# The scaling of the four outputs by the root moves from VectorE to ScalarE

## What was changed

ScalarE scales the four output banks by the root into four buffers (`o_tmp`), the first two after its silu of chunk 1, the others in chunk 2. VectorE multiplies each buffer by the gate and adds it to x, all four between its evictions of chunk 2. `yn_done`, on which TensorE waits, now comes from ScalarE. `sq` shrinks from four buffers to two.

```diff
-            o_tmp = [sb(f"o_tmp{i}", [P, D], F32) for i in range(2)]
+            o_tmp = [sb(f"o_tmp{i}", [P, D], F32) for i in range(NT)]
...
+                def scaled(t, a):                                   # ScalarE
+                    act.wait_ge(rrms_done, t + 1)
+                    fence(act)
+                    act.activation(o_tmp[a][:], ps_y[a][:], ACT.Copy, scale=rrms[:, a:a + 1]).then_inc(yn_done, 1)
...
                 def window(span, n, j, reused, ending=None):        # ScalarE
                     evict(span, n, j, 0, 0, reused)
                     evict(span, n, j, 0, 1, reused)
                     if j:
                         high(n, j - 1, reused)
+                    if ending is not None and j == 2:
+                        scaled(ending, 2)
                     evict(span, n, j, 1, 0, reused)
+                    if ending is not None and j == 2:
+                        scaled(ending, 3)
...
                     silu(n, j)
+                    if ending is not None and j == 1:
+                        for a in range(2):
+                            scaled(ending, a)
...
-                def scaled(t, b, a):                                # VectorE
-                    dve.wait_ge(rrms_done, t + 1)
+                def gate_output(t, b, a):
+                    dve.wait_ge(yn_done, NT * t + a + 1)
                     dve.wait_ge(gb_loaded, (b + 1) * DMA)
-                    if a >= 2:
-                        dve.wait_ge(o_done, NT * t + a - 1)
                     fence(dve)
-                    dve.scalar_tensor_tensor(out=o_tmp[a % 2][:], in0=ps_y[a][:], scalar=rrms[:, a:a + 1], in1=gate_of[GB][:],
-                                             op0=ALU.mult, op1=ALU.mult).then_inc(yn_done, 1)
+                    dve.tensor_tensor(o_tmp[a][:], o_tmp[a][:], gate_of[GB][:], ALU.mult).then_inc(o_gated, 1)
...
                     if finishing:                                   # VectorE, chunk 2
-                        scaled(ending[0], ending[2], 2)
+                        gate_output(ending[0], ending[2], 0)
                     evict(span, n, j, 0, 3)
                     if finishing:
-                        scaled(ending[0], ending[2], 3)
+                        output(ending[0], ending[1], 0)
+                        gate_output(ending[0], ending[2], 1)
...
                     evict(span, n, j, 1, 2)
                     if finishing:
-                        output(ending[0], ending[1], 2)
+                        output(ending[0], ending[1], 1)
+                        gate_output(ending[0], ending[2], 2)
...
                     evict(span, n, j, 1, 3)
...
                     if finishing:
+                        output(ending[0], ending[1], 2)
+                        gate_output(ending[0], ending[2], 3)
                         output(ending[0], ending[1], 3)
...
-                    if ending is not None and j == 1:
-                        t, i, b = ending
-                        for a in range(2):
-                            scaled(t, b, a)
-                        for a in range(2):
-                            output(t, i, a)
```

More of the change, by code:

```diff
@@ L1453, in adaln_block @@
             act_part = [sb(f"act_part{s}", [P, 3, TOK], F32R) for s in range(2)]
-            sq = [sb(f"sq{i}", [P, D], BF16) for i in range(4)]
+            sq = [sb(f"sq{i}", [P, D], BF16) for i in range(2)]
             ss = sb("ss", [P, NT], F32)
@@ L1482, in adaln_block @@
             yn_done = sem("yn_done")
+            o_gated = sem("o_gated")
             o_done = sem("o_done")
@@ L1862, in closing @@
                         square(t, a)
+                    for a in range(NT):
+                        scaled(t, a)
                 bodies(act, opening, steady, closing)
@@ L1939, in mean_square @@
                                              op0=ALU.mult, op1=ALU.add).then_inc(meansq_done, 1)
-                def scaled(t, b, a):
-                    dve.wait_ge(rrms_done, t + 1)
+                def gate_output(t, b, a):
+                    dve.wait_ge(yn_done, NT * t + a + 1)
                     dve.wait_ge(gb_loaded, (b + 1) * DMA)
-                    if a >= 2:
-                        dve.wait_ge(o_done, NT * t + a - 1)
                     fence(dve)
-                    dve.scalar_tensor_tensor(out=o_tmp[a % 2][:], in0=ps_y[a][:], scalar=rrms[:, a:a + 1], in1=gate_of[GB][:],
-                                             op0=ALU.mult, op1=ALU.mult).then_inc(yn_done, 1)
+                    dve.tensor_tensor(o_tmp[a][:], o_tmp[a][:], gate_of[GB][:], ALU.mult).then_inc(o_gated, 1)
                 def output(t, i, a):
-                    dve.wait_ge(yn_done, NT * t + a + 1)
+                    dve.wait_ge(o_gated, NT * t + a + 1)
                     fence(dve)
-                    dve.tensor_tensor(x1[i][:, a, :], x1[i][:, a, :], o_tmp[a % 2][:], ALU.add).then_inc(o_done, 1)
+                    dve.tensor_tensor(x1[i][:, a, :], x1[i][:, a, :], o_tmp[a][:], ALU.add).then_inc(o_done, 1)
                 def window(span, n, j, following=None, ending=None):
@@ L2027, in closing @@
                     for a in range(NT):
-                        scaled(t, b, a)
+                        gate_output(t, b, a)
                         output(t, i, a)
```

## The program it belongs to

```python
h = _layernorm(x, axis=-1) * (1 + cb) + sb
gate_up = einsum('bsh,oh->bso', h, w_gu)          # 4 x 1024 tokens, 512 wide, 2 x 1408 out
h = silu(gate) * up
y = einsum('bsi,hi->bsh', h, w_down)              # back to 512 wide
rms = sqrt(mean(y * y, axis=-1) + EPS)
return x + gb * (y / rms)
```

## Where the time went without the edit

| what | value |
|---|---|
| median of three runs | 1825.29 us (1824.48 to 1829.52) |
| the profiled execution: its time, its span | 1825.74 us, 1824.0 us |
| TensorE matmul busy (PE) | 1717.5 us, 94% |
| VectorE busy (DVE) | 1210.5 us, 66% |
| ScalarE busy (ACT) | 864.4 us, 47% |
| GpSimd busy (POOL) | 842.9 us, 46% |

### One profiled run, no edit

One profiled execution on the slowest core, in us unless ns is written; L12 is line 12 of the kernel. 1 busy time (PEld: TensorE's weight loads), 2 busy tenths in 40 slices (PEclk: granted clock), 3 DMA queues, 4 the chain that ended last, 5 costly groups with the idle time before them and its releaser, 6 DMA issues. The chain is left out here.

```text
span 1824.0 us, 30577 instructions
## 1 busy us (share of the span) xinstructions
PE 1717.5 (94%) x9562; PEld 1189.1 (65%) x9562; DVE 1210.5 (66%) x2664; ACT 864.4 (47%) x1646; POOL 842.9 (46%) x836
## 2 busy tenths in 40 slices
PE   7999999969999999999999868999999999999996
PEld 6787787745555555555555436777777777777775
DVE  6736768557777777777777444666666666666664
ACT  2322222235555555555556434545454545454553
POOL 3100000035444445444444435666666666666675
PEclk9989999979999999999999989999999999999998
DMA  7557655655555555554553224020202020202000
GB/s 281 194 170 235 224 201 172 205 117 124 136 127 137 127 122 138 128 127 113 126 127 99 88 71 125 24 76 24 77 24 75 24 76 24 75 24 75 1 24 24
DMA packets 156316, 198.83 MB, mean 109 GB/s; under 512 B 14194, under 2 KB 80754, under 8 KB 155646
## 3 DMA queue, kind: packets, MB, share of 16 engines
q1 hardware_dynamic: 155646, 196.48, 37.8%
q10 hardware_dynamic: 512, 0.53, 0.1%
HBM read 117.78 MB, written 78.66 MB: 108 GB/s over the span
## 5 line engine op out<-in xcount | busy, mean ns | idle before, releaser
L1305 ACT ACTIVATE probsT<-ps_st 128x512 f32<-128x512 f32 (+3 forms) x768 | 336.9, 492 | 277.9 <-PE ps_st L1168 233.2
L1727 PE MATMUL bank<-h_part,guT 128*128 128x512 f32 x1408 | 392.8, 400 | 32.6 <-DVE acc L1920 14.8
L1920 DVE SCALAR_TENSOR_TENSOR acc<-bank,gsc,acc 128x512 f32<-128x512 f32 x352 | 263.5, 749 | 191.6 <-ACT acc L1805 120.2
L1727 PEld LDWEIGHTS bank<-h_part,guT 128*128 128x128 f32 x1408 | 262.7, 190 | 109.9 <-DVE acc L1920 31.2
L1736 PE MATMUL ps_y<-dnT,act_part 128*128 128x512 f32 x1056 | 300.5, 397 | 14.0 <-POOL act_part L1655 8.2
L187 DVE CUSTOM_DVE_ANT_0 ps_r<-ps_r,lower 128x128 f32<-128x128 f32 (+1 forms) x480 | 224.7, 511 | 114.3 <-PE ps_r L174 110.6
L1662 POOL TENSOR_TENSOR acc<-acc,second 128x512 f32<-128x512 f32 x176 | 232.0, 1325 | 144.8 <-DVE acc L1920 143.5
L1168 PE MATMUL ps_st<-qstack,kstack 98*128 98x512 f32 (+2 forms) x768 | 284.9, 389 | 6.0 <-DMA qstack<-cT 4.8
L1736 PEld LDWEIGHTS ps_y<-dnT,act_part 128*128 128x128 f32 x1056 | 197.5, 189 | 67.1 <-POOL act_part L1655 13.1
L174 PE MATMUL ps_r<-kstack,qstack 96*128 96x512 f32 (+1 forms) x720 | 239.8, 365 | 0.0
L1168 PEld LDWEIGHTS ps_st<-qstack,kstack 98*128 98x128 f32 x768 | 143.7, 190 | 143.7 <-issue 70.2
(11 more groups left out here) (156 smaller groups left out, 2051.3 us busy)
## 6 DMA issues: line engine op xcount, KB each, us to landing
qstack<-q_hi SPq DMA_DIRECT2D x64, 256.0 KB, 4.3
kstack<-k_hi SPq DMA_DIRECT2D x64, 256.0 KB, 5.7
xh<-in_L_attn_x_dram SPq DMA_DIRECT2D x32, 256.0 KB, 4.4
q_hi<-qk_out SPq DMA_DIRECT2D x32, 256.0 KB, 2.3
q_lo<-qk_out SPq DMA_DIRECT2D x32, 256.0 KB, 2.7
k_hi<-qk_out SPq DMA_DIRECT2D x32, 256.0 KB, 2.0
k_lo<-qk_out SPq DMA_DIRECT2D x32, 256.0 KB, 2.4
v_rows<-v_out SPq DMA_DIRECT2D x32, 256.0 KB, 2.0
```

The source lines that it names most:

```text
L1305: act.activation(probsT[blk % RING][:, h, at:HALF], ps_st[u % RING][:, at:HALF], ACT.Exp).then_inc(exp_done, 1)
L1727: ins = pe.matmul(span.bank(unit)[:], guT[:, g, o:o + P], h_part[y][:, g, :], start=(y == 0), stop=(y == 1))
L1920: dve.scalar_tensor_tensor(out=a, in0=span.bank(unit)[:], scalar=gsc[:, o:o + 1], in1=a, op0=ALU.mult, op1=ALU.add).then_inc(dve_freed, 1)
```

## Forecast, written ahead of the run

TensorE was taken to set the pace in the feed-forward loop. Late output banks (6 us), the last step's extra stage (0.7 us) and contention with late stores (4 us) were added to the time before, giving 1836 us, range 1826 to 1850.

## On the chip

The kernel now needs 2.3% more time.

| | kernel before | kernel changed |
|---|---|---|
| median | 1827.03 us (1824.48 to 1829.52) | 1867.92 us (1867.10 to 1870.41) |
| ratio to before, 95% interval | 1 | 1.0229 [1.0216, 1.0242] |
| span of the profiled execution | 1824.0 us | 1868.7 us |
| TensorE matmul busy (PE) | 1717.5 us | 1738.4 us |

The account below looks back on a forecast made before the run.

Parts of the forecast that it names:

- The contention between VectorE and GpSimd: Third chunk at step ends: more VectorE operations from SBUF beside GpSimd's work, 4 us in all as the likeliest.
- The late release of the output banks: At seven step ends: banks released behind ScalarE's silu, net about 0.8 us lost each, 6 us together.
- The step on contention: Third chunk: eight operations from SBUF, not four, against the same GpSimd work; 0 to 3 us more at some ends.
- The step on the order of ScalarE: Second chunk's end: scaling behind the late silu frees the first bank near 1199.0, not 1197.24; TensorE 1.8 us later.
- The old 1.51 us wait for an eviction: TensorE's wait at 1201.79 behind VectorE's two adds, at a step's end; the change was to remove it.
- The step on the stores and the gate load: Step ends: stores finish later, and the gate load behind them; part of 0 to 3 us at some ends.
- The tail: After the last step: ScalarE's scaling is one more stage ahead of VectorE, 0.7 us.
- The other side: Seven ends: silu released early frees banks by 1197.9, saved 1.51 us outweighs; near 1818 us; chance of faster 0.10.

## Review

### Why the prediction was wrong

The forecast was 1836 us (1826 to 1850), 10.7 us above the median of the kernel before at that time, 1825.29 us; the changed kernel took 1867.92 us, slower by 40.9. The direction was right and so were several steps, but three terms of the sum failed by size. The contention between VectorE and GpSimd was put at 4 us; the exclusion that the products by the gate brought was worth 24.1. The late release of the output banks was put at 6 us; taking it back was worth 7.4 us, and 12.5 us once the products were out. The fall of TensorE's clock was not in the sum, and matmuls were busy 20.9 us longer. These figures overlap and do not add up.

**The main cause.** Before the change VectorE scaled, gated and added the first two outputs at the end of the second chunk, mostly in time in which it otherwise waited (in the changed kernel it sits idle there for 3.67 us until ScalarE's first eviction of the third chunk). The change moves that work behind this point, so that four products by the gate and four adds stand among and behind the four evictions of the third chunk: twelve operations from 1203.61 to 1215.63 us, 12.0 us with 0.8 us of pauses, where their undisturbed times (4 x 0.75 and 8 x 0.68) come to 8.4. And the product has changed its kind. Fused with the scaling out of PSUM it took 732 to 750 ns in every case; as a product of two buffers in SBUF it takes 0.68 us alone and up to 1.78 us when GpSimd is at work. With the four products left out the kernel took 1837.5 us: 30.4 of the 40.9 us are theirs. With an operation of the same length but one SBUF input in their place (statistics of the same buffer) it took 1843.8 us, so 24.1 us are the mutual exclusion with GpSimd and 6.3 us their own time, consequences on TensorE included. The statistics write 6 values and not 512; that this is not what made the difference is argued from the evictions, which write 512 with one SBUF input and took 736 to 754 ns in every case.

The Trainium skill, "SBUF — State Buffer", section "Who interferes with whom", says that a VectorE instruction with two SBUF inputs contends with a GpSimd instruction that reads SBUF, and that one with at most one SBUF input outside the two-port modes does not. This case's traces agree: 1162 ns on average for the product, 684 ns for the one-input statistics in the same places.

**The step on contention: named, and far too small.** The prediction counted eight operations from SBUF in the third chunk where there had been four. In the timeline before, two of the four adds stood at the end of the second chunk, so the third chunk went from two to eight. In the whole feed-forward part the 32 adds before took 36.2 us on VectorE where 0.68 us each makes 21.8; the 32 products and 32 adds now take 37.2 + 32.9 = 70.1 us where 0.68 us each makes 43.5. What such operations lose grew from 14.4 to 26.6 us, by 12.2 us on VectorE alone, before anything that TensorE loses by it.

**The step on the order of ScalarE: right in what it said, too small in what it would cost.** The prediction said that the first output bank comes free 1.8 us later for TensorE, behind the late silu. Measured, the wait there grew from 0.82 to 2.52 us, and all seven from 5.8 to 17.8 us. But of this 0.9 to 1.1 us was to be given back in the same chunk. The old 1.51 us wait for an eviction did go, and yet the waits for evictions stood at 15.8 us against 14.8 before: new ones of up to 2.8 us arose in the next chunk, behind VectorE's longer chain. With the scalings moved ahead of the silu alone the kernel still took 1860.6 us, only 7.4 us less, because TensorE then waited for VectorE instead. With that and the products left out, together, it took 1825.0 us, the time of before, and 12.5 us less than with the products alone left out: the late banks are the second cause, partly hidden behind the first.

**The missing term: the clock.** The sum counted a wait as its own length. Behind TensorE's wait of 2.52 us the granted clock was 0.57 in the next 3.98 us, near its lower level of 1.2 GHz, and behind the 3.07 us wait 0.67 in 5.13 us; over the loop the mean fell from 1.00 to 0.97, and the same matmuls were busy 20.9 us longer in all, half of the loss by themselves. With a pair of gate and up units worked inside that wait, it was 1.61 us long at the first step's end, the mean clock of the loop was 1.00 again, and the kernel took 11.1 us less although TensorE's waits in sum fell by 1.3 us only: the clock is a cost beside the waits, and it came with the long ones, though not with each of them. This cuts across the first count: the 30.4 us of the products hold 15.1 us of matmul busy time (1738.4 against 1723.3 us without them), of which by the mean clock of the loop (0.97 over 712 us, 0.98 over 680 us without them) some 8 us are the clock, an estimate.

**The step on the stores and the gate load: right in mechanism, too small.** The prediction named them as a part of 0 to 3 us at some ends. Counted from the first output statistics, the last add ends 5.9 us later (1215.63 - 1193.72 = 21.9 us against 1206.35 - 1190.32 = 16.0 us), the gate load behind the four stores leaves 5.9 us later, and TensorE waits 9.4 us in three places for the gated residual. With the load put ahead of the stores the kernel took 1851.7 us, 16.3 us less. This overlaps with the products' 30.4 us: leaving them out cut the same wait to 3.3 us.

**The tail held.** After the last step the extra ScalarE stage was put at 0.7 us. From the end of the root to the end of the last add it was 6.3 us before (1815.13 to 1821.39) and is 6.8 us now (1859.26 to 1866.10).

**The other side.** A silu released early enough would have made the change pay, it said, near 1818 us. With the first two scalings put ahead of the silu the first two banks came free in time (the third cost a wait of 1.10 us at the first step's end), and the kernel was still 33.3 us slower than before: that way was shut by VectorE's chain.

### What to carry to other kernels

Taking work off an engine helps only if the rest stays in the stretch where that engine waited; moving the rest among evictions that another engine waits for makes it critical. When an operation is split, look at where its operands now lie: the product that cost nothing extra out of PSUM became one that excludes GpSimd. And price a wait on TensorE by what follows it: here the waits grew by 22.4 us, with single ones past 2.5 us, and the matmuls, at half clock for a stretch behind most of the long ones, were busy 20.9 us longer.

### What was not expected of the hardware

The clock fell behind single waits of 2.5 us in a loop that is otherwise busy throughout: it was 1.00 in the same place of the kernel before, where the waits were 0.82 and 1.51 us, and 0.57 behind 2.52 us. It was not the same each time: of the changed kernel's seven waits for the output banks, all of 2.52 to 2.69 us, six were followed by a lower clock and one by 1.00, and of two evictions waited for, 2.19 and 2.26 us long, the shorter was followed by 0.57 and the longer by 1.00. Of the waits of 0.8 to 1.8 us in the loop none was followed by a lower clock in the next 4 us, in any of the eight traces. The matmul of this kernel took 0.39 us at the upper level and up to 0.80 us at the lower. The Trainium skill, "TensorE: Matmul & The Clock Gate", section "Part 1: The HAM clock gate", names these two levels, 1.2 and 2.4 GHz; the trace agrees, 796 ns against a median of 392. The exclusion works both ways: GpSimd's subtraction, 1290 ns on average before, took 1.78 us beside the 1.78 us product.
